# Logits as row-tiled fp32 products, and six of seven fp8 quantisation steps on GpSimd

## The chip, the cores and the metric

The kernel runs as one program on the 8 cores of one Trainium2 chip. Each core computes 8 of the 64 sequences and exchanges nothing with the others; every core holds all the weights. The metric is the device time in microseconds of the slowest core. Five engines of a core matter: TensorE (matmuls, called PE in the profile), VectorE (DVE), ScalarE (ACT), GpSimd (POOL) and SyncE (SP), which issues DMAs. Each runs its own queue in order and waits on semaphores.

## The reference

A sequence has T=128 tokens of D=256 channels. Four layers of a gated state-space tower come first, then one layer of hashed attention, then a linear layer on an input rounded to fp8. What the change touches is in the last two:

```python
# attention: 16 heads of 16 channels, 8 tables of 16 rows = 128 slots
projK   = einsum('bhtd,dp->bhtp', K, planes_T)            # 32 numbers per head and token
logitsK = einsum('bhtlk,kr->bhtlr', tanh(projK)/scale, protos_T)
probsK  = softmax(logitsK, axis=-1)                       # over the 16 rows of each table
bucket_K, bucket_V = probsK^T K, probsK^T V
attn    = softmax(Q bucket_K / sqrt(16));  out = attn bucket_V;  h += out Wo^T + bo
# fp8 layer
x_q  = clip(layernorm(h)/input_scale, -448, 448)
x_dq = x_q.astype(float8_e4m3fn).astype(float32) * input_scale
h   += x_dq (weight_fp8 * weight_scale)^T + bias
```

## The kernel before

**The tower.** `STEPS` = 16 steps (4 layers of 4 groups, each of two sequences) run as a software pipeline until about 218 us. The weights and activations are split into a high and a low fp32r part, and `three` (L1209) makes each product out of three passes. After step 15 come a prologue (`attention_body(-1)`, the tanh of the first projections) and the attention stage.

**The attention stage.** Every engine has an `attention_body(i)`, called for i = 0 to 11, with the order of its own queue written out by hand. In iteration i a sequence b=i gets its logits and table softmax, b=i-1 its buckets and scores, b=i-2 its head outputs, its product with Wo and the residual sum with its statistics, b=i-3 its normalisation and fp8 rounding, b=i-4 the fp8 product's result. `SEQS` is 8, so i=3 is the first iteration with a rounding and i=8 to 11 are the tail that has no new sequence.

**Logits.** Heads are grouped in HC=4 chunks of HQ=4. For chunk c the tile `th_h[:, i, c, :]` holds 4 heads x 32 projected tanh values on the partitions and 128 tokens along the free axis. `protos` is block diagonal: on the 32 rows of head j only columns 128j to 128j+127 are not zero. One product of 128 rows with all 512 columns therefore gives four heads at once in bank `big[c]`, in three fp32r passes. For the split ScalarE computes each tanh twice (`th_f` and `th_h`, L636 and L637), GpSimd subtracts (`rest_of_tanh`, L438, in the odd iterations), and the prologue splits `protos` (L777 on ScalarE, L1191 on VectorE). VectorE takes the maxima (`most_logits`, L933), subtracts them (`shift_logits`, L941), ScalarE exponentiates, VectorE sums (`total`, L949) and inverts (L955), and GpSimd multiplies `e` in four pieces (L448) for the buckets (`buckets`, L1417).

**fp8 rounding.** The seven steps work on 128x256 tiles `v` and `ulp` and all run on VectorE: `scaled(0..2)` (L972 normalise, L976 scale and clip above, L978 clip below) and `rounding(0..3)` (L986 keep the exponent bits, L991 the addend, L993 add, L997 subtract into `qv`). They are strewn between the other VectorE work of the iteration. TensorE transposes `qv` (`turn_input`, L1442), ScalarE copies it (L710), TensorE multiplies (`fp8_layer`, L1431) in the next iteration, VectorE adds (`result`, L1013) to `hb`, which GpSimd made from `h` and the bias (L454), and SyncE stores it.

**TensorE's order** in iteration i: logits(i), buckets(i-1), (turn_norm), turn_scores(i-2, 0), fp8_layer(i-4), scores half 0 (b=i-1), turn_scores 1 and 2, scores half 1, turn_scores 3, projection 0, heads (i-2), projection 1, bucket_turn, the Wo product (i-2), turn_input(i-3), projection kv for i+1. `turn_scores` waits for `share_scores` on GpSimd (L431), j by j.

**GpSimd's order** in iteration i: the four e products (L448), in i=2 and 4 `norm_scale` (L424), hb (L454), in odd i `rest_of_tanh`, share_scores 0 to 3 (L431), rstd2 (L464), in even i xt_bo (L470). After i=3 come the `gains` of the last step (L382, L385).

The scores (L1411) are plain fp32 products of row tiles: 32 rows of `qp` and `bkt` per head, 128x128 output, in two halves of 8 (c = 0..3, two heads j of different rows).

Of the kernel before, what the change touches and what calls it, by code (L numbers as in the profile page):

```python
# [19 lines left out]
ALU = mybir.AluOpType  # L20
# [15 lines left out]
def build(nc, t, out, dims):  # L36
# [4 lines left out]
    TS = 2  # L41
# [14 lines left out]
    with ExitStack() as ctx:  # L56
# [61 lines left out]
        protos_h, protos_l = (uh_all[:, i].rearrange("p m t -> p (m t)")[:, 0:HQ * S] for i in range(2))  # L118
# [13 lines left out]
        th_f = u_all[:, 2].rearrange("p m t -> p (m t)").rearrange("p (s c t) -> p s c t", s=TS, c=HC)  # L132
        th_h, th_l = (win_h[1][:, i, :].rearrange("p (s c t) -> p s c t", s=TS, c=HC) for i in range(2))
# [52 lines left out]
        protos_high, protos_low = sem("protos_high"), sem("protos_low")  # L186
# [3 lines left out]
        th_low = sem("th_low")  # L190
# [103 lines left out]
        with nc.Block() as block:  # L294
# [48 lines left out]
            def _(pool):  # L343
# [82 lines left out]
                def attention_body(i):  # L426
# [7 lines left out]
                    def rest_of_tanh(half):  # L434

                        await_taken(pool, (f"p{half}", i + 1))
                        c = slice(2 * half, 2 * half + 2)
                        nc.gpsimd.tensor_tensor(th_l[:, :, c], th_f[:, :, c], th_h[:, :, c].bitcast(F32),  # L438
                                                ALU.subtract).then_inc(th_low, 1)

                    new_tables = i % 2 and live(i + 1)
# [13 lines left out]
                    if new_tables:  # L455
                        rest_of_tanh(0), rest_of_tanh(1)
# [36 lines left out]
            def _(act):  # L493
# [130 lines left out]
                def attention_body(i):  # L624

                    def take_projection(what):
# [4 lines left out]
                        if kind in ("p0", "p1"):  # L631
# [4 lines left out]
                            nc.scalar.activation(th_f[:, :, c], split, ACT.Tanh)  # L636
                            last = nc.scalar.activation(th_h[:, :, c], split, ACT.Tanh)  # L637
# [138 lines left out]
                act.wait_ge(protos_full, 1)  # L776
                nc.scalar.activation(protos_h, protos[:], ACT.Copy).then_inc(protos_high, 1)  # L777
# [8 lines left out]
            def _(dve):  # L786
# [142 lines left out]
                def attention_body(i):  # L929
# [37 lines left out]
                    def scaled(step):  # L967

                        b = i - 3
                        if step == 0:  # L970
                            dve.wait_ge(rstd2_in, b + 1)
                            ins = nc.vector.tensor_scalar(v, h, mv2[:, 0:1], rstd2[:, 0:1], ALU.subtract, ALU.mult)  # L972
                        else:
                            dve.wait_ge(v_in, 3 * b + step)
                        if step == 1:
                            ins = nc.vector.tensor_scalar(v, v, scal[:, 6:7], FP8_MAX, ALU.mult, ALU.min)  # L976
                        elif step == 2:
                            ins = nc.vector.tensor_scalar(v, v, -FP8_MAX, None, ALU.max)  # L978
                        ins.then_inc(v_in, 1)

                    def rounding(step):

                        b = i - 3
                        if step == 0:
                            dve.wait_ge(v_in, 3 * b + 3)
                            ins = nc.vector.tensor_scalar(ulp.bitcast(U32), v.bitcast(U32), 0x7F800000, None,  # L986
                                                          ALU.bitwise_and)
                        else:
                            dve.wait_ge(quant, 4 * b + step)
                        if step == 1:  # L990
                            ins = nc.vector.tensor_scalar(ulp, ulp, 2.0 ** -6, 1.5 * 2.0 ** 20, ALU.max, ALU.mult)  # L991
                        elif step == 2:
                            ins = nc.vector.tensor_tensor(v, v, ulp, ALU.add)  # L993
                        elif step == 3:
                            if b:
                                dve.wait_ge(q_turned, b)
# [624 lines left out]
```

## Time and profile before

| | |
|---|---|
| median of 3 runs | 382.67 us (382.6 to 386.21) |
| span of the profiled execution, slowest core (5) | 380.9 us |
| spans of the 8 cores | 377.9 to 380.9 us |
| mean granted TensorE clock, 8 cores | 0.970 to 0.981 |
| busy: PE / DVE / ACT / POOL | 333.5 / 325.5 / 273.6 / 261.0 us |
| chain that ended last | PE 47%, DVE 34%, issue 6%, ACT 5%, POOL 5%, DMA 3% |

The profile is of one execution on its slowest core. A line of the chain of waits gives a start, a length and what ran then; it is followed back from the last instruction, at each step to what released it. A line of the timeline gives start, length, engine, source line and operation, what was written and read, how many instructions are merged in it, and in brackets how long the engine had been idle and who ended that. On a merged line the length reaches from the first start to the last end.

### The profile page before, as it was taken

What the parts mean: (1) busy time and instruction counts of PE and PEld (TensorE: products, weight loads), DVE (VectorE), ACT (ScalarE), POOL (GpSimd) and SP (SyncE); (2) the same over time, 40 slices, a digit from 0 to 9 for tenths busy, and PEclk for the clock granted to TensorE, in tenths of its full rate; (3) what the DMA queues carried; (4) which work ended last, traced back from release to release, by engine and by line L of the source; (5) the groups of instructions that cost most, each with busy time, mean ns of one, the idle gap of its engine ahead of it and who ended that gap; (6) DMA issues with size and microseconds to landing.
All of it is one profiled execution on the core that took longest, in us unless ns stands there. A gap on an engine that the chain in (4) does not pass through costs nothing.

```text
span 380.9 us, 8454 instructions; the slowest of 8 cores (377.9 to 380.9 us)
## 1 busy us (share of the span) xinstructions
PE 333.5 (88%) x2968; PEld 308.4 (81%) x2968; DVE 325.5 (85%) x755; ACT 273.6 (72%) x690; POOL 261.0 (69%) x233
## 2 busy tenths in 40 slices
PE   0489899999999999999994999999898979997782
PEld 0379799999999999999994997777777767875671
DVE  0488889999989999999997899699989998989764
ACT  2487977779878788887763554896868686967940
POOL 6433887688887798687796594956595757657521
PEclk9999899999999999999999798999999999999987
DMA  6933042110121111101000000000000000000000
GB/s 122 265 90 98 15 99 71 29 57 23 34 71 31 55 57 35 49 3 55 2 3 0 0 2 3 1 3 2 3 0 15 2 16 1 15 12 5 16 15 28
DMA packets 8474, 13.35 MB, mean 35 GB/s; under 512 B 2032, under 2 KB 4208, under 8 KB 8432
## 3 DMA queue, kind: packets, MB, share of 16 engines
q1 hardware_dynamic: 8048, 11.76, 11.1%
q0 software_dynamic: 384, 1.05, 1.0%
q8 instruction: 24, 0.39, 0.4%
q14 instruction: 18, 0.15, 0.1%
HBM read 11.75 MB, written 1.05 MB: 34 GB/s over the span
## 4 chain that ended last, share of the span: by engine, by line
PE 47%; DVE 34%; issue 6%; ACT 5%; POOL 5%; DMA 3%; DVEq 0%; POOLq 0%
PE bank L1218 25%; PE bank L1279 11%; DVE lmax L933 4%; DVE lsum L949 4%; PE bank L1234 4%; DVE nmx L960 3%; DVE u_all L941 2%; DVE gate_all L941 2%; ACT x_res L670 2%; POOL emb L354 2%; PE bank L1250 2%; PE bank L1252 2%; DMA emb<-in_tok_emb,idx 2%; DVE qv L997 2%; DVE nt L920 2%
## 5 line engine op out<-in xcount | busy, mean ns | idle before, releaser
L861 DVE SCALAR_TENSOR_TENSOR u_all<-bank,par,u_all 128x254 f32<-128x254 f32 (+2 forms) x192 | 77.0, 464 | 1.7 <-ACT u_all L558 1.5
L1218 PE MATMUL bank<-xh,win_h 128*128 128x256 f32 x256 | 54.4, 295 | 1.4 <-ACT xh L511 1.4
L1218 PE MATMUL bank<-xl,win_h 128*128 128x256 f32 x256 | 52.7, 288 | 0.0
L1218 PE MATMUL bank<-xh,win_l 128*128 128x256 f32 x256 | 52.7, 288 | 0.0
L670 ACT ACTIVATE x_res<-bank,nmx 128x128 f32<-128x128 f32 x128 | 45.8, 397 | 5.5 <-DVE nmx L960 5.4
L367 POOL TENSOR_TENSOR ul_all<-u_all,uh_all 128x512 fp32r<-128x512 f32 x32 | 41.4, 1295 | 8.2 <-ACT u_all L577 8.2
L373 POOL TENSOR_TENSOR yl<-u_all,yh 128x512 fp32r<-128x512 f32 x32 | 41.1, 1297 | 4.4 <-ACT yh L519 4.3
L1218 PEld LDWEIGHTS bank<-xh,win_h 128*128 128x128 f32 x256 | 41.2, 198 | 1.9 <-issue 1.8
L1218 PEld LDWEIGHTS bank<-xh,win_l 128*128 128x128 f32 x256 | 41.1, 197 | 0.0
L1218 PEld LDWEIGHTS bank<-xl,win_h 128*128 128x128 f32 x256 | 41.0, 197 | 0.0
L431 POOL TENSOR_TENSOR x_res<-x_res,srec 128x512 f32<-128x512 f32 x31 | 32.4, 1059 | 12.3 <-DVE srec L965 12.3
L1279 PE MATMUL bank<-wo_h,yh 128*128 128x256 f32 x128 | 36.4, 284 | 0.0
L1279 PE MATMUL bank<-wo_l,yh 128*128 128x256 f32 x128 | 36.2, 283 | 0.0
L1279 PE MATMUL bank<-wo_h,yl 128*128 128x256 f32 x128 | 36.2, 283 | 0.0
L361 POOL TENSOR_TENSOR xl<-x_res,xh 128x512 fp32r<-128x512 f32 x15 | 19.5, 1300 | 23.9 <-ACT xh L511 23.9
L558 ACT ACTIVATE u_all<-bank,par 128x256 f32<-128x256 f32 x64 | 32.7, 562 | 2.5 <-PE bank L1218 2.1
L519 ACT ACTIVATE yh<-u_all 128x512 fp32r<-128x512 f32 x32 | 20.0, 626 | 17.6 <-DVE u_all L811 17.6
L576 ACT ACTIVATE uh_all<-u_all 128x512 fp32r<-128x512 f32 x32 | 20.1, 627 | 14.5 <-DVE u_all L861 14.4
L670 ACT ACTIVATION_READ_ACCUMULATOR x_res<-bank,nmx 128x1 f32 x128 | 30.4, 237 | 0.0
L804 DVE SCALAR_TENSOR_TENSOR bank<-u_all,par,bank 128x256 f32<-128x256 f32 x64 | 29.0, 477 | 0.0
L448 POOL TENSOR_TENSOR u_all<-u_all,lrec 128x512 f32<-128x512 f32 x16 | 16.7, 1068 | 17.8 <-DVE lrec L955 17.8
L933 DVE TENSOR_REDUCE lmax<-bank 128x32 f32<-128x512 f32 x32 | 21.4, 678 | 5.1 <-PE bank L1218 5.1
(161 smaller groups left out, 1047.1 us busy)
## 6 DMA issues: line engine op xcount, KB each, us to landing
win_raw<-in_win SPq DMA_DIRECT2D x8, 512.0 KB, 5.7
wo_raw<-in_wo SPq DMA_DIRECT2D x4, 512.0 KB, 3.8
wc_raw<-in_wc SPq DMA_DIRECT2D x8, 128.0 KB, 2.8
out<-zn SPq DMA_DIRECT2D x8, 128.0 KB, 1.7
wb_raw<-in_wb SPq DMA_DIRECT2D x4, 128.0 KB, 4.9
protos<-in_protos SPq DMA_DIRECT2D x32, 0.2 KB
win_raw<-in_wq SPq DMA_DIRECT2D x1, 512.0 KB, 4.1
win_raw<-in_wkv SPq DMA_DIRECT2D x1, 512.0 KB, 4.3
```

The lines of the kernel that those rows point to most:

```text
L367: nc.gpsimd.tensor_tensor(ul[s % 2][:, c], u[s % UB][:, c], uh[s % 2][:, c].bitcast(F32), ALU.subtract).then_inc(u_low, 1)
L373: nc.gpsimd.tensor_tensor(yl[:, c], u[s % UB][:, c], yh[:, c].bitcast(F32), ALU.subtract).then_inc(y_low, 1)
L431: nc.gpsimd.tensor_tensor(e2[:, j], e2[:, j], srec[:, j, :].unsqueeze(2).broadcast_to([P, HC, S]), ALU.mult).then_inc(share_in, 1)
L519: nc.scalar.activation(yh[:, c], u[s % UB][:, c], ACT.Copy).then_inc(y_high, 1)
L558: last = nc.scalar.activation(u[i % UB][:, m], xin[p][:, m % 2], ACT.Identity, bias=par[:, k_par, 16 + m:17 + m], scale=par[:, k_par, 4 * ...
L576: nc.scalar.activation(uh[i % 2][:, c], u[i % UB][:, c], ACT.Silu)
L670: last = nc.scalar.activation(e2[:, j, c, :], big[j][:, c * S:(c + 1) * S], ACT.Exp, bias=nmx[:, j, c:c + 1], accum_out=ssum[:, j, c:c + 1])
L804: nc.vector.scalar_tensor_tensor(hc[p][:, m % 2], u[s % UB][:, m], par[:, s // G, 20 + m:21 + m], hc[p][:, m % 2], ALU.mult, ALU.add).then ...
L861: nc.vector.scalar_tensor_tensor(dst[:, :, n:T], src[:, :, 0:T - n], par[:, k_par, 4 * m + 3 - n:4 * m + 4 - n], dst[:, :, n:T], ALU.mult, ...
L933: nc.vector.tensor_reduce(lmax[:, c, :], big[c][:].rearrange("p (a r) -> p a r", r=R), AX.X, ALU.max).then_inc(lmax_in, 1)
L1218: last = nc.tensor.matmul(outp, l(k), r(k), start=(n == 0), stop=(n == 3 * chunks - 1))
L1279: last = nc.tensor.matmul(z_of(s)[:, j, :], a[:, m, j * T:(j + 1) * T], w[b_][:, m, :], start=False, stop=(m == MC - 1 and n == 2), skip_g ...
```

## The change

Two things are changed, both in the attention stage.

Logits: the tanh is kept once, in fp32 (`th`), and the product is made per head from 32 rows of `th` and the 32x128 block of `protos`, 16 fp32 matmuls in two halves, with head j of chunk c going to bank `big[j]`, columns c. The splits of tanh and of `protos` and their semaphores go. The layout of `e` becomes (j, c) and `buckets` waits once for all four e products.

fp8 rounding: GpSimd runs scaled(0..2) at the head of its iteration and rounding(1..3) right behind hb; VectorE keeps only L986, now `exponents`, placed behind total(0).

```diff
+                    if live(i - 3):
+                        scaled(0), scaled(1), scaled(2)
                     if live(i):
                         for c in range(HC):
...
                         pool.wait_ge(res_in, i - 3)
                         nc.gpsimd.tensor_tensor(hb, h, bias[:], ALU.add).then_inc(hb_in, 1)
-                    if new_tables:
-                        rest_of_tanh(0), rest_of_tanh(1)
+                        rounding(1), rounding(2), rounding(3)
...
+                        if step == 0:
+                            pool.wait_ge(rstd2_in, b + 1)
+                            ins = nc.gpsimd.tensor_scalar(v, h, mv2[:, 0:1], rstd2[:, 0:1], ALU.subtract, ALU.mult)
+                        else:
+                            pool.wait_ge(v_in, 3 * b + step)
+                        if step == 1:
+                            ins = nc.gpsimd.tensor_scalar(v, v, scal[:, 6:7], FP8_MAX, ALU.mult, ALU.min)
+                        elif step == 2:
+                            ins = nc.gpsimd.tensor_scalar(v, v, -FP8_MAX, None, ALU.max)
...
+                        pool.wait_ge(quant, 4 * b + step)
+                        if step == 1:
+                            ins = nc.gpsimd.tensor_scalar(ulp, ulp, 2.0 ** -6, 1.5 * 2.0 ** 20, ALU.max, ALU.mult)
+                        elif step == 2:
+                            ins = nc.gpsimd.tensor_tensor(v, v, ulp, ALU.add)
+                        elif step == 3:
+                            if b:
+                                pool.wait_ge(q_turned, b)
+                            ins = nc.gpsimd.tensor_tensor(qv[:], v, ulp, ALU.subtract)
...
-                            nc.scalar.activation(th_f[:, :, c], split, ACT.Tanh)
-                            last = nc.scalar.activation(th_h[:, :, c], split, ACT.Tanh)
+                            last = nc.scalar.activation(th[:, :, c], split, ACT.Tanh)
...
-                    if live(i - 3):
-                        scaled(0)
                     if live(i):
                         total(0)
+                    if live(i - 3):
+                        exponents()
                     if live(i - 1):
                         most_scores(0)
...
+                        pe.wait_ge(p_in, HQ * b + HQ)
                         for c in range(HC):
-                            pe.wait_ge(p_in, HC * b + c + 1)
...
-                            three(big[c][:], lambda k: th_h[:, i % TS, c, :], lambda k: th_l[:, i % TS, c, :],
-                                  lambda k: protos_h, lambda k: protos_l, 1).then_inc(logits_in, 1)
+                        for half in range(2):
+                            js = (2 * half, 2 * half + 1)
+                            if i == 1:
+                                pe.wait_ge(shifted, js[-1] + 1)
+                            elif i > 1:
+                                pe.wait_ge(es_in, HQ * (i - 2) + js[-1] + 1)
+                            for c in range(HC):
+                                for j in js:
+                                    rows = slice(j * W, (j + 1) * W)
+                                    last = nc.tensor.matmul(big[j][:, c * S:(c + 1) * S], th[rows, i % TS, c, :],
+                                                            protos[rows, j * S:(j + 1) * S], start=True, stop=True)
+                                    if c == HC - 1:
+                                        last.then_inc(logits_in, 1)
```

In the tail VectorE's order becomes, for i=8, most_scores(0), exponents, most_scores(1), most_scores(2), score_reciprocal, most_scores(3), and for i>8 `result` (but for i=9), exponents, heads_low, in i=9 `result`, residual_sum and the statistics.

## Rows read from the trace of the kernel before

**Rows 1.** Length; busy PE, PEld, DVE, ACT, POOL; clock; DMA: tower's end, i=4, i=5.
```profile
201.00:218.60 17.60, 12.53 (x74) 11.87 (x75) 14.12 (x38) 7.40 (x14) 10.31 (x10) 0.81 0.00 0
280.40:300.20 19.80, 18.33 (x185) 15.45 (x184) 18.81 (x41) 13.53 (x48) 13.38 (x15) 1.00 0.02 8
300.20:318.50 18.30, 15.35 (x173) 13.25 (x173) 16.89 (x35) 14.79 (x50) 12.91 (x13) 1.00 0.03 9
```

**Rows 2.** Chain of waits (start, length): a tanh in i=1, fp8 steps in i=3.
```profile
240.30 0.49 ACT win_h L637
...
267.94 0.32 DVE wo_raw L972
...
270.44 0.17 DVE wo_raw L976
...
272.34 0.40 DVE wo_raw L978
...
273.21 0.15 DVE wo_raw L986
...
273.95 0.55 DVE wo_raw L991
...
275.78 0.62 DVE wo_raw L993
...
276.42 1.41 DVE qv L997
```

**Rows 3.** Chain of waits: scaled(0) and total(0) of i=4, end of i=5.
```profile
285.85 1.02 DVE wo_raw L972
286.87 1.13 DVE lsum L949
...
314.52 1.41 DVE qv L997
316.42 2.10 PE bank L1218 x9
```

**Rows 4.** Timeline of GpSimd in i=4 and i=5.
```profile
284.08 1.28 POOL L382 TENSOR_TENSOR xt<-xt,gain 128x512 f32<-128x512 f32 x1
285.44 1.28 POOL L385 TENSOR_TENSOR xt<-xt,shift 128x512 f32<-128x512 f32 x1
...
296.33 0.71 POOL L424 TENSOR_TENSOR rstd<-var,half_neg 128x2 f32<-128x2 f32 x1 [2.30 <-DVE var L912]
...
303.68 1.27 POOL L470 TENSOR_TENSOR xt<-xt,bo 128x512 f32<-128x512 f32 x1
...
311.39 2.13 POOL L448 TENSOR_TENSOR u_all<-u_all,lrec 128x512 f32<-128x512 f32 x2 [0.69 <-DVE lrec L955]
313.48 0.73 POOL L454 TENSOR_TENSOR wo_raw<-wo_raw,bias 128x256 f32<-128x256 f32 x1
```

**Rows 5.** Groups by line, GpSimd: count, busy us, mean ns, idle.
```profile
L349 POOL MEMSET planes<- 128x256 f32 x1 | 0.3, 302 | 0.0
L346 POOL TENSOR_SCALAR_AFFINE_SELECT ident<-ident 128x128 f32<-128x128 f32 x1 | 0.3, 288 | 0.2 <-POOL ident L344 0.2
```

**Rows 6.** Timeline: transposes after a gap, logits of i=6, a half of scores.
```profile
209.60 1.09 PE L1361 MATMUL bank<-ident,nt 128*128 128x128 f32 x4 [3.60 <-DVE nt L920]
...
317.64 2.90 PE L1218 MATMUL bank<-uh_all,win_h 128*128 128x512 f32 x12
...
353.34 1.16 PE L1411 MATMUL bank<-wc_raw,emb 32*128 32x128 f32 x16
...
354.53 0.69 DVE L960 TENSOR_REDUCE nmx<-bank 128x4 f32<-128x512 f32 x1 [0.33 <-PE bank L1411]
```

**Rows 7.** Chain of waits in the tail.
```profile
369.41 0.85 POOL wo_raw L454
...
371.75 0.56 POOL rstd L464
...
375.76 0.70 PE bank L1448 x2
...
378.18 0.48 DVE zn L1013
```

More of the change, by code:

```diff
@@ L432, in share_scores, with scaled, rounding @@
                                                 ALU.mult).then_inc(share_in, 1)
[L434 to L441, printed above, removed]
+                    def scaled(step):
+                        b = i - 3
+                        if step == 0:
[7 more added lines that the diff above has]
+                            ins = nc.gpsimd.tensor_scalar(v, v, -FP8_MAX, None, ALU.max)
+                        ins.then_inc(v_in, 1)
+                    def rounding(step):
+                        b = i - 3
+                        pool.wait_ge(quant, 4 * b + step)
[7 more added lines that the diff above has]
+                            ins = nc.gpsimd.tensor_tensor(qv[:], v, ulp, ALU.subtract)
+                        ins.then_inc(quant, 1)
+                    if live(i - 3):
+                        scaled(0), scaled(1), scaled(2)
                     if live(i):
@@ L965, in score_reciprocal, with exponents @@
                         nc.vector.reciprocal(srec[:, j, :], ssum[:, j, :]).then_inc(srec_in, 1)
-                    def scaled(step):
+                    def exponents():
                         b = i - 3
[L970 to L996, printed above, removed]
-                            ins = nc.vector.tensor_tensor(qv[:], v, ulp, ALU.subtract)
-                        ins.then_inc(quant, 1)
+                        dve.wait_ge(v_in, 3 * b + 3)
+                        nc.vector.tensor_scalar(ulp.bitcast(U32), v.bitcast(U32), 0x7F800000, None,
+                                                ALU.bitwise_and).then_inc(quant, 1)
                     def heads_low():
@@ L1056, in attention_body @@
                         result()
-                        most_scores(0), scaled(0), most_scores(1)
-                        scaled(1), scaled(2), rounding(0)
-                        most_scores(2), score_reciprocal(i - 1, 0), rounding(1)
-                        most_scores(3), rounding(2), rounding(3)
+                        most_scores(0), exponents(), most_scores(1), most_scores(2), score_reciprocal(i - 1, 0), most_scores(3)
                         score_reciprocal(i - 1, 1)
@@ L1077, in attention_body @@
                         if live(i - 3):
-                            scaled(1), scaled(2), rounding(0), rounding(1), rounding(2)
+                            exponents()
                         if live(i - 2):
@@ L1082, in attention_body @@
                             result()
-                        if live(i - 3):
-                            rounding(3)
                         if live(i - 2):
@@ L1099, in attention_body @@
                         result()
-                    if live(i - 3):
-                        scaled(0)
                     if live(i):
                         total(0)
+                    if live(i - 3):
+                        exponents()
                     if live(i - 1):
@@ L1108, in attention_body @@
                         total_reciprocal(0)
-                    if live(i - 3):
-                        scaled(1)
                     if live(i - 1):
@@ L1132, in attention_body @@
                         score_reciprocal(i - 1, 0)
-                    if live(i - 3):
-                        rounding(2), rounding(3)
                     if i % 2 == 0 and i > 0 and live(i + 2):
@@ L1189, in _ @@
                 y_sum(STEPS - 1, 0), y_sum(STEPS - 1, 1), y_sum(STEPS - 1, 2), y_gate(STEPS - 1, 0), y_sum(STEPS - 1, 3)
-                dve.wait_ge(protos_high, 1)
-                nc.vector.tensor_tensor(protos_l, protos[:], protos_h.bitcast(F32), ALU.subtract
-                                        ).then_inc(protos_low, 1)
                 y_gate(STEPS - 1, 1)
```

37 lines of the change are left out of this document (9 added, 28 removed).

## The prediction

> **What bounds the kernel now.** I read the busy table, then the chain of waits, then the attention stage by iterations, then GpSimd's own timeline. The tower of layers ends near 218 us and the diff hardly touches it. From there eight sequences pass through a software pipeline, one new sequence per iteration i, each iteration starting at its first lmax. VectorE is busy for 18.81 of 19.80 us in i=4 and 16.89 of 18.30 in i=5; GpSimd only for 13.38 and 12.91 [rows 1]. The seven fp8 steps of one sequence lie on the chain of waits at L972 to L997 and cost VectorE 0.32 + 0.17 + 0.40 + 0.15 + 0.55 + 0.62 + 1.41 = 3.62 us in i=3 [rows 2]. Read so, VectorE is the bound and six of the seven steps, 3.47 us, leave it.
>
> The chain says something more. It leaves VectorE at the last step, qv, and goes through TensorE (transposes of qv, the kv projection, the first logits) back to VectorE's first lmax: qv from 314.52 to 315.92, then TensorE from 316.42 to 318.52 [rows 3]. TensorE takes its queue in order: `turn_input` waits for qv, and behind it stand `project(kv)` and the next iteration's logits. So qv is a gate of the ring, and what counts is when GpSimd delivers it, not only how much VectorE sheds.
>
> **Prices on GpSimd.** The trace has no tensor_scalar on GpSimd. Steps L993 and L997 are two-input tensor_tensor of 128x256, as is hb: 0.73 us (313.48) [rows 4]. A step that waits for the one ahead on its own engine starts 0.08 late: 284.08 + 1.28 = 285.36, the next at 285.44 [rows 4]. For one input X, the nearest rows: a memset of 128x256 takes 302 ns, an affine select of 128x128 288 ns, so between 0.29 and 0.58 at twice the columns [rows 5]. The bounds are 0.30 (memset, no input) and 0.73 (hb, two inputs). I take X = 0.5, towards the upper end of the affine select's, since it reads one input, as these steps do. Then scaled(0..2) last 3X + 0.16 = 1.7 us, and rounding(1..3) last X + 2 x 0.81 = X + 1.62 = 2.12 us.
>
> The Trainium skill, "GPSIMD Engine Reference", section "Engine selection", says elementwise work belongs on VectorE, GpSimd being about twice as slow with two inputs and roughly at line rate with one. By it the two-input steps lean the same way in the trace, though less (0.73 for hb on GpSimd against 0.62 for L993 on VectorE), and X would be near the lower bound; what that gives is the second rival.
>
> **Part 1, logits.** Removed: 12 matmuls of 512 columns, 2.90 us from 317.64; the first lmax follows at 318.52, 0.88 after their start [rows 3, 6]. Added: 16 of the shape that the scores have (32 rows, 128x128), in two halves. A half of scores starts at 353.34 and releases nmx at 354.53, 1.19 us [rows 6]; the second half follows about 1.05 later. TensorE sheds some 0.8 us, but the first lmax comes 1.19 - 0.88 = 0.3 us later behind the same start. Where TensorE sets the start of an iteration this part alone costs 0.3. The new waits (both tanh halves, all of y_full and z_normed in front of i=0) are met before 217.64; es_in for j=3 at i>1 is met during the kv projection. ScalarE loses one tanh in two, 0.49 each [rows 2], 0.98 per odd iteration. In i=1 these stand on the chain (exp_scores(2) is behind them on ScalarE, VectorE waits for it), so -1.0. In i=0, +0.2. GpSimd loses rest_of_tanh in i=1, 3 and 5, which balances the rounding ahead of share_scores there. The splits of `protos` cost nothing today (both engines wait there), so nothing is won. The single wait of `buckets` is met, as they run an iteration later; in i=7 they run in the same one, start 0.66 later at most and are covered by the earlier lrec below.
>
> **Part 2, an ordinary iteration, i=5.** GpSimd ends xt_bo at 303.68 + 1.27 = 304.95 [rows 4], the three scaled steps at 306.7, before VectorE wants to run `exponents` (about 307.1): no stall. VectorE drops 0.32 + 0.17 + 0.40 and keeps 0.15 earlier in its queue, so lrec for the last two e products comes 0.74 us sooner: they start at 311.39 - 0.74 = 310.65 and hb at 313.48 - 0.74 = 312.74. Behind hb stand rounding(1..3): 312.74 + 0.73 + 2.12 = 315.6 for qv, against 315.92 today [rows 3, 4]. Minus 0.35, and the logits give back 0.3: -0.1, rounded. i=3 is alike (-0.1). In i=6 today's qv is shorter than the 1.41 of i=5, and the same sum gives 0. So the 3.5 us that VectorE sheds turn into VectorE idle: the ring is then lrec, e products, hb, rounding, transposes, kv, logits.
>
> **i=4 is worse.** GpSimd has `gains` (284.08 to 286.72) ahead of scaled(0). The scaled steps end at 286.72 + 1.7 = 288.4, while VectorE, rid of the first step (285.85, 1.02 long), starts total(0) at 285.85 and is ready for `exponents` 1.13 later, at 287.0 [rows 3]. It waits 1.5 us and everything after it in its queue too. Further on, norm_scale (296.33 today, waiting for VectorE's variance) now has hb and the three roundings queued behind it [rows 4]. The variance comes earlier by what L993 and L997 take ahead of it (0.62 for the first alone [rows 2]; I take 0.7, an estimate, as heads_low ahead of both is held by ScalarE): 295.6 + 0.67 + 0.73 + 2.12 = 299.1 for qv, which VectorE had done today before its statistics. From qv's end to the logits TensorE needs 317.64 - 315.92 = 1.72, then 1.19, so the next lmax is at 302.0 instead of 300.2 [rows 1]: +1.8.
>
> **The tail, i=7 to 11.** No projection covers anything. Three places. In i=7 rounding stands ahead of share_scores, so rstd2 and `scaled` of i=8 start some 0.5 later; in i=8 `exponents` waits for them ahead of most_scores(1), which holds ScalarE's exp_scores(1) and heads_high: the W_o product comes 0.8 later, an estimate. In i=9, rstd2 of the last sequence, issued at 371.75 today [rows 7], stands behind hb and rounding of the one before: hb at 369.41 + 0.8 = 370.2, then 0.73 + 2.12: 373.05, which is 0.5 more than the 0.8. In i=10, from rstd2 to the last transposes takes 375.76 - 371.75 = 4.0 us today; then 0.55 + 1.7 to 375.3, hb waits for result(6), which needs 378.18 - 375.76 = 2.4 us from its transposes (375.5) [rows 7], then 0.73 + 2.12: 378.35. Against 375.76: +2.6.
>
> **Sum.** +0.2 - 1.0 - 0.1 + 1.8 - 0.1 + 0 + 2.6 = +3.4 us on a span of 380.9, so 384.3. The median of the runs, 382.67, lies 1.8 above that span: 386.1.
>
> **Rivals.**
> 1. *Steps as dear as two-input ones*, X = 0.73. Each scaled step and rounding(1) adds 0.23. i=4: four of them in series, +0.9; i=3, 5, 6: the rounding and a stall of `exponents`, +1.4 together; the tail: four in series in each of i=8, 9, 10, 12 x 0.23 = 2.8, and a stall of 0.6 in i=7. Together +5.7: 391.8. For it: two arithmetic stages and a scalar operand per partition. Chance 0.2.
> 2. *Line rate*, X = 0.30, the memset's row. The same places shrink: i=4 by 4 x 0.2 = 0.8, i=3, 5, 6 by 0.2 each, the tail by half of its twelve (ScalarE's queue takes over), 1.2: 386.1 - 2.6 = 383.5. The page "GPSIMD Engine Reference" of the Trainium skill speaks for this one. Chance 0.17.
> 3. *The clock falls.* In i=4 TensorE has nothing from the end of W_o (near 296) to 299.1. In the stretch 201 to 218.6 it sat idle for 3.60 us, four transposes then took 1.09, and the granted clock averaged 0.81, 1.2 GHz for part of it; in i=4 and 5 it is 1.00 [rows 1, 6]. Of the 1.72 + 1.19 us above some 2.4 is matmul time, which doubles at the lower level: +2.4, 388.5, more if other iterations follow. Against it: today's gaps of a microsecond leave the clock at 1.00. Chance 0.17.
> 4. *Faster: VectorE's relief comes through.* If the e products, hb and roundings on GpSimd run so quickly that qv is 1 us sooner in i=3, 5, 6 and i=4's gate vanishes, VectorE's own work is the bound again and 5 iterations win 1 to 2 us each: about 376. It decides where rounding(1..3) lasts under some 1.1 us, half my 2.12; against it stands hb's row, as two of the three have its shape, 1.46 alone. Chance 0.06.
> The forecast keeps 0.4.
>
> **How the numbers follow.** About 1% (3.8 us) is what a measurement can tell from no change here. The forecast's own spread is 383.5 to 388.5; it lies 0.4 below the bound of 386.5, so I count 0.23 as same and 0.17 as slower. Rival 2 is same (0.17), rivals 1 and 3 slower (0.37), rival 4 faster. Faster 0.06, same 0.4, slower 0.54. The range of 8 in 10 takes in rivals 1 to 3 with their ends: 381.8 to 392.5.
>
> **What would show it.** In the changed profile: tensor_scalar on GpSimd near 0.5; VectorE busy down by some 25 us, but not the span, with idle ahead of its first lmax released by TensorE in every iteration; TensorE idle ahead of the transposes of qv, released by GpSimd; `exponents` in i=4 waiting 1.5 for GpSimd; i=5 still 18.3 long, i=4 21.6; the last transposes 5 us after the last rstd2. I am wrong if iterations fall to 16 or 17 us, or if GpSimd's steps lie outside 0.3 to 0.73.

## The result and the profile after

The changed kernel takes 410.81 us (median of 4 runs, 409.9 to 429.04) against 382.63 us of the kernel before in the same comparison: 1.0708 times as long, 95% interval 1.0654 to 1.0762. The forecast was 386.1 with a range of 381.8 to 392.5. The direction was right, the size was not: +28.2 us instead of +3.4, above the whole range. The 429.04 is a slow execution, in which the cores of one die ran some 4 to 5% longer at a lower granted clock; ratios here leave such executions out.

The page of the profile after, busy times and the granted clock over the span, then the chain by engine:

```profile
span 408.1 us, 8741 instructions; the slowest of 8 cores (403.9 to 408.1 us)
...
PE 336.5 (82%) x3128; PEld 313.5 (77%) x3128; DVE 304.0 (74%) x706; ACT 270.0 (66%) x681; POOL 294.5 (72%) x273
...
PEclk9999899999999999999969969998986999969685
...
PE 50%; POOL 19%; DVE 17%; issue 6%; ACT 4%; DMA 2%; POOLq 0%; DVEq 0%
```

VectorE did shed 325.5 - 304.0 = 21.5 us of work. GpSimd's busy time grew by 294.5 - 261.0 = 33.5 us, net of `rest_of_tanh`, which it lost, and its share of the chain went from 5% to 19%. Five of the six moved steps by line, and hb (L472), GpSimd, behind 240 us (busy, mean ns, idle in front):

```profile
L435 POOL TENSOR_SCALAR wo_raw<-wo_raw,mv,rstd 128x256 f32<-128x256 f32 x8 | 9.9, 1234 | 0.4
L439 POOL TENSOR_SCALAR wo_raw<-wo_raw,scal 128x256 f32<-128x256 f32 x8 | 9.2, 1147 | 0.8
L449 POOL TENSOR_SCALAR wo_raw<-wo_raw 128x256 f32<-128x256 f32 x8 | 8.6, 1072 | 1.0 <-DVE wo_raw L985 0.5
L441 POOL TENSOR_SCALAR wo_raw<-wo_raw 128x256 f32<-128x256 f32 x8 | 6.9, 858 | 0.7
L472 POOL TENSOR_TENSOR wo_raw<-wo_raw,bias 128x256 f32<-128x256 f32 x8 | 5.8, 730 | 1.4 <-DVE zn L1001 1.4
L455 POOL TENSOR_TENSOR qv<-wo_raw 128x256 f32<-128x256 f32 x8 | 5.8, 728 | 0.6
```

The four steps with one tensor input take 0.86 to 1.23 us. They cost more than the two-input steps of the same size, and all four lie above the forecast's upper bound of 0.73. One ordinary iteration, i=5, in the chain of waits after (start, length, what ran):

```profile
314.35 1.23 POOL wo_raw L435
...
315.68 1.16 POOL wo_raw L439
...
316.91 0.87 POOL wo_raw L441
...
317.80 0.29 DVE wo_raw L985
...
321.49 2.08 POOL u_all L466 x2
323.57 0.70 POOL wo_raw L472
...
324.36 1.07 POOL wo_raw L449
...
326.32 0.73 POOL qv L455
...
327.10 0.44 PE bank L1415 x2
327.53 1.40 PE bank L1185 x6
328.93 1.14 PE bank L1439 x19
330.07 0.73 DVE lmax L947 x2
```

The ring, that is the loop of waits that leads from one iteration's first lmax to the next, is the one that the forecast described from the e products on. It is longer by a piece in front: scaled(0..2), from 314.35 to 317.78, now gate `exponents` on VectorE, which stands ahead of the maxima of the scores and of the reciprocals in VectorE's queue. The next table is worked out from the timelines: from the first lmax of one iteration to that of the next, in us, and from the last iteration's first lmax to the end ("tail"). Each row is one core's execution, the slowest except where said.

| | i=0 | 1 | 2 | 3 | 4 | 5 | 6 | tail |
|---|---|---|---|---|---|---|---|---|
| before | 11.1 | 15.5 | 17.3 | 18.0 | 19.7 | 18.4 | 17.7 | 44.7 |
| after | 11.7 | 16.0 | 17.2 | 20.6 | 25.7 | 20.6 | 19.4 | 58.6 |
| logits part alone | 11.7 | 16.1 | 17.3 | 18.2 | 19.6 | 18.5 | 18.0 | 46.6 |
| fp8 part alone | 11.6 | 15.5 | 17.2 | 20.1 | 24.8 | 20.2 | 19.8 | 57.9 |
| after, 112 columns | 11.7 | 16.0 | 17.2 | 18.8 | 22.6 | 18.8 | 18.1 | 51.3 |
| after, exponents late (core 1) | 11.7 | 16.0 | 17.3 | 18.8 | 22.4 | 19.1 | 18.5 | 56.4 |
| after, tail on VectorE | 11.7 | 16.1 | 17.3 | 20.5 | 25.6 | 20.5 | 19.4 | 48.4 |
| both (core 1) | 11.7 | 16.0 | 17.3 | 18.8 | 22.4 | 19.1 | 18.5 | 45.4 |
| last two steps alone | 11.0 | 16.6 | 17.3 | 17.5 | 18.6 | 17.9 | 17.2 | 46.0 |

So the loss lies in i=3 to 6 (+12.5 us) and in the tail (+13.9), where the fp8 steps run, and hardly in front of them. The cores enter the attention stage some 2 to 3.5 us apart in every kernel; that scatter is in each span and not in this table.

### The profile page after: what moved, and what is told of

It reads as the page before. It is cut to its first block, busy times and chain, and to the rows that moved or that the text cites. A ratio compares the mean times of both kernels' runs of the same rounds, so it can differ in the third digit from the quotient of the medians.

```text
span 408.1 us, 8741 instructions; the slowest of 8 cores (403.9 to 408.1 us)
## 1 busy us (share of the span) xinstructions
PE 336.5 (82%) x3128; PEld 313.5 (77%) x3128; DVE 304.0 (74%) x706; ACT 270.0 (66%) x681; POOL 294.5 (72%) x273
## 4 chain that ended last, share of the span: by engine, by line
PE 50%; POOL 19%; DVE 17%; issue 6%; ACT 4%; DMA 2%; POOLq 0%; DVEq 0%
PE bank L1185 25%; PE bank L1246 10%; PE bank L1201 3%; DVE lmax L947 3%; POOL wo_raw L435 2%; DMA emb<-in_tok_emb,idx 2%; POOL wo_raw L439 2%; DVE lsum L963 2%; PE bank L1217 2%; PE bank L1219 2%; POOL wo_raw L449 2%; POOL emb L350 2%; DVE gate_all L955 2%; PE bank L1439 2%; PE bank L1234 2%
## 5 line engine op out<-in xcount | busy, mean ns | idle before, releaser
L686 ACT ACTIVATE x_res<-bank,nmx 128x128 f32<-128x128 f32 x128 | 45.4, 384 | 16.1 <-DVE nmx L974 16.0
L357 POOL TENSOR_TENSOR xl<-x_res,xh 128x512 fp32r<-128x512 f32 x15 | 19.6, 1306 | 24.3 <-ACT xh L528 24.3
L536 ACT ACTIVATE yh<-u_all 128x512 fp32r<-128x512 f32 x32 | 20.1, 627 | 18.3 <-DVE u_all L825 18.3
L686 ACT ACTIVATION_READ_ACCUMULATOR x_res<-bank,nmx 128x1 f32 x128 | 28.7, 224 | 0.0
L1378 PE MATMUL bank<-wc_raw,emb 32*128 32x128 f32 x256 | 19.5, 292 | 6.8 <-DVE u_all L955 4.4
```

The source lines that it names most:

```text
L536: nc.scalar.activation(yh[:, c], u[s % UB][:, c], ACT.Copy).then_inc(y_high, 1)
L686: last = nc.scalar.activation(e2[:, j, c, :], big[j][:, c * S:(c + 1) * S], ACT.Exp, bias=nmx[:, j, c:c + 1], accum_out=ssum[:, j, c:c + 1])
```

## The experiments

**The two parts apart.** First the logits part alone, with the fp8 steps left on VectorE, and no other edit than the diff's own lines on `th`, `protos`, the logits loop and `buckets`.

> The logits part alone; the seven fp8 steps stay on VectorE as before. Theory A (the loss is the price of tensor_scalar on GpSimd and the ring behind it): this part costs next to nothing, +0.2 in i=0, at most 1.0 less in i=1, 0.3 more in each of the two or three iterations that TensorE starts, so 382.6 plus or minus 1.5. Rival B (the row-tiled fp32 products cost TensorE its clock, as i=1 of the changed kernel shows slow projections from 237 to 242 us): i=1 is again 16.0 us long, the clock is below that of before in several iterations, and the time is 386 to 392.

386.29 us, ratio 1.0096 (1.0077 to 1.0116). It costs 3.9 us where the first theory had it cost nothing; the size is the rival's. Then the fp8 part alone, on the old logits:

```diff
+                    if live(i - 3):
+                        scaled(0), scaled(1), scaled(2)
                     if live(i):
                         ...
                         nc.gpsimd.tensor_tensor(hb, h, bias[:], ALU.add).then_inc(hb_in, 1)
+                        rounding(1), rounding(2), rounding(3)
```

> The fp8 part alone; the logits stay three fp32r passes and GpSimd keeps rest_of_tanh, behind the roundings. Theory A: nearly the whole loss, 408 to 413 us: the forecast ring with X = 1.08 in place of 0.5. rest_of_tanh adds 2.9 us to GpSimd in i=1, 3, 5 in front of share_scores, which is a few us more. Rival B: clearly less than the changed kernel, under 403.

407.15 us, ratio 1.0655 (1.0633 to 1.0676), so +24.7, a little under the first theory's bounds and above all that the rival allowed. 3.9 + 24.7 = 28.6, against the 28.2 of the whole change: the parts add up, and six sevenths of the loss is the fp8 part.

**Shorter steps.** The changed kernel with the four one-input steps on 112 of their 256 columns; it leaves out the remaining columns of v and ulp. One of the four, the others alike:

```diff
-                            ins = nc.gpsimd.tensor_scalar(v, h, mv2[:, 0:1], rstd2[:, 0:1], ...)
+                            ins = nc.gpsimd.tensor_scalar(v[:, 0:112], h[:, 0:112], mv2[:, 0:1], rstd2[:, 0:1], ...)
...
```

> The changed kernel, but the four tensor_scalar steps on GpSimd compute only the first 112 of 256 columns (the rest of v and ulp is left as it was, so the fp8 result is not the reference's). That makes them near the 0.5 us that the forecast assumed. Theory A: the forecast's other terms hold, and the time is near 386.1 us, 384 to 389. Rival: the sum had other errors too (clock, the tail), and the time stays above 391. If a tensor_scalar of 112 columns takes far more than 0.5 us, its price is mostly fixed.

```profile
L435 POOL TENSOR_SCALAR wo_raw<-wo_raw,mv,rstd 128x112 f32<-128x112 f32 x8 | 6.0, 752 | 0.4
...
L439 POOL TENSOR_SCALAR wo_raw<-wo_raw,scal 128x112 f32<-128x112 f32 x8 | 5.3, 667 | 0.8
...
L449 POOL TENSOR_SCALAR wo_raw<-wo_raw 128x112 f32<-128x112 f32 x8 | 4.7, 592 | 0.9 <-DVE wo_raw L985 0.2
...
L441 POOL TENSOR_SCALAR wo_raw<-wo_raw 128x112 f32<-128x112 f32 x8 | 4.0, 498 | 0.7
```

395.96 us, ratio 1.0355 (1.033 to 1.038). The steps now take 0.63 us on average, inside the forecast's bounds, and 14.9 of the 28.2 us come back. Yet 396 is not the 384 to 389 expected, and lies above the rival's 391. These steps are still 0.13 us dearer than the forecast's 0.5. At the same rate, 14.9 us for 1.08 - 0.63 = 0.45, that would be another 4 (an estimate), so the price stands for some 19 of the 24.7 us by which the forecast was short. Some 5 to 6 us lie in other places, which the next runs look for.

**The last two steps alone.** The kernel before with only the two tensor_tensor steps (L993, L997) moved to GpSimd, right behind the e products and ahead of hb, in iterations 3 to 7. VectorE's first step gets one more wait, for the last of the sequence ahead.

```diff
...
                             nc.gpsimd.tensor_tensor(ev, ev, rv, ALU.mult).then_inc(p_in, 1)
+                    if live(i - 3) and i < SEQS:
+                        last_rounding()
...
```

> The kernel before, with only the last two roundings (tensor_tensor, 0.73 us on GpSimd) moved to GpSimd, right behind the e products and ahead of hb, in i=3 to 7; scaled(0..2), the exponent step and rounding(1) stay on VectorE, and so does everything in the tail. Theory A (qv is the gate of the ring): qv comes at 13.7 instead of 15.1 to 15.8 us into the iteration, the transposes then wait for the Wo product instead, each of i=3 to 7 is some 0.5 to 0.8 shorter: 378.5 to 380.5 us. Rival C (VectorE's busy time is the bound): VectorE sheds 5 x 2.0 us, so up to 10 us less, 373. Rival D: the port or the new waits take it back, 382 to 384.

380.69 us, ratio 0.9953 (0.9938 to 0.9969). This one beats the kernel before, by half a per cent, and lies just past the upper end of the first theory's 378.5 to 380.5: i=3 to 6 take 17.5, 18.6, 17.9 and 17.2 us, 2.6 less together, and i=7 gives nothing (tail 44.6 on six cores, 46.0 on the other two). Moving work to GpSimd is no loss in itself. Two cheap steps right where the ring comes by gain a little; four dear ones in front of it lose much.

**The wait of `exponents`.** The changed kernel, one call moved:

```diff
                         total(0)
-                    if live(i - 3):
-                        exponents()
                     ...
                         most_scores(3)
+                    if live(i - 3):
+                        exponents()
```

> The changed kernel with VectorE's step of the exponents moved from ahead of the maxima of the scores to behind the last of them (iterations 3 to 7); nothing else. Theory A: VectorE's wait for GpSimd's third step (3.21 us in iteration 4, 1.26 in iteration 6 of the changed kernel) holds back the maxima, the reciprocals and so the e products. Without it GpSimd starts the e products right behind its third step: its idle 1.47 us of iteration 4 goes, some 1.5 us less in each of iterations 3 to 6; and TensorE's idle stretch of 4.11 us in iteration 4 shrinks below 1.5 us, so that the granted clock stays at 1.00 there and gives back another 2 to 4 us. Time 401 to 404 us, iteration 4 below 22 us. Theory B: the ring is set by GpSimd's own queue (three steps ahead of the products, two behind them) and the wait is only where VectorE spends it: time 408 to 411, iteration 4 over 24 us.

403.14 us, ratio 1.0524 (1.0488 to 1.056): 7.7 us less than the changed kernel, as the first theory had it, and 1.5 us less in i=5. Iteration 4 came to 22.3 to 22.5 us on five cores and 23.2 to 23.4 on three, above the "below 22" expected, and the clock that was to stay at 1.00 fell. The timeline of this run, GpSimd and then TensorE in i=4 of core 6, one of the three:

```profile
289.45 4.17 POOL L466 TENSOR_TENSOR gate_all<-gate_all,lrec 128x512 f32<-128x512 f32 x4
```

```profile
297.95 0.69 PE L1415 MATMUL bank<-ident,qv 128*128 128x128 f32 x2 [3.94 <-POOL qv L455]
298.29 2.06 PE L1185 MATMUL bank<-win_h,win_l 128*128 128x512 f32 x4
```

The four e products now run in one piece, right behind the scaled steps, with norm_scale, hb and the roundings behind them without a pause, and TensorE waits 3.94 us for qv (3.93 on core 1, with 22.4). GpSimd's queue is the bound of this iteration, and the gap in TensorE, with the lower clock behind it, has moved from the heads' products to the transposes.

**The tail's steps back on VectorE.** The changed kernel with all seven steps on VectorE in iterations 8, 9 and 10 only, in the order of the kernel before (`if live(i - 3) and i < SEQS` around both groups on GpSimd). VectorE's first step there also waits for the last of the sequence ahead.

> The changed kernel with all seven fp8 steps back on VectorE for the last three sequences' steps only (iterations 8, 9 and 10, behind the last full iteration), in the order of the kernel before; iterations 3 to 7 stay as changed. Theory A: the 12 us by which the stretch behind the last full iteration is longer than with the logits part alone (58.6 against 46.6 us) are GpSimd's slower steps in the chain of those iterations: the stretch falls to 46 to 48 us and the time to 398 to 400. Theory B: a part of it comes from iteration 7, whose late steps are handed on: the stretch stays over 51 us, the time over 403.

400.44 us, ratio 1.047 (1.0449 to 1.0491), tail 48.4: both numbers at or just past the upper end of the first theory's bounds, and under the rival's. 10.4 us come back. What the last sequence's steps cost in the chain of waits of the changed kernel:

```profile
394.52 0.72 POOL qv L455
395.25 0.54 POOL rstd L481
...
395.88 1.24 POOL wo_raw L435
...
399.34 0.82 DVE wo_raw L985
...
402.98 0.70 PE bank L1415 x2
```

From rstd2 to the transposes 402.98 - 395.25 = 7.7 us, against 4.0 before [rows 7]; and the rstd itself waited for the qv of the sequence ahead on the same engine.

**Both edits together.**

> The changed kernel with both edits tried alone before: the exponents' step behind the last maximum of the scores (alone 403.14 us, 7.7 less than the changed kernel), and the last three sequences' steps on VectorE (alone 400.44, 10.4 less). Theory A: the two losses lie in different stretches and add up: 392 to 394 us, with the stretch behind the last full iteration at 47 to 49 us, and what is left over the logits part alone (386.29) is the fp8 input that is late at the end of iterations 3 to 6, mostly iteration 4. Theory B: they are one loss seen twice: 397 to 401.

390.86 us, ratio 1.0198 (1.0175 to 1.0221), 1.1 under the first theory's 392 to 394. 19.95 us come back, where the two alone gave 7.67 + 10.37 = 18.0. They are two losses, not one seen twice. The tail of 45.4, under the 47 to 49 expected, shows that a part of the 48.4 came from iteration 7, where `exponents` still held VectorE. What is left over the logits part alone is 390.86 - 386.29 = 4.6 us. In the table i=3 to 6 hold +0.6, +2.8, +0.6, +0.5 = 4.5, and the tail is 1.2 shorter than there; the rest is scatter of the cores' starts and of executions.

**What the clock costs.** TensorE in the changed kernel's i=4, by timeline, and the granted clock of the same stretches (length, busy by engine, clock, DMA):

```profile
291.94 0.40 PE L1185 MATMUL bank<-win_l,win_h 128*128 128x256 f32 x2
296.44 1.94 PE L1486 MATMUL bank<-pe_t,bkv 128*32 128x128 f32 x32 [4.11 <-issue]
```

```profile
292.00:296.00 4.00, 0.33 (x3) 0.13 (x2) 2.58 (x5) 1.65 (x9) 2.44 (x4) 1.00 0.00 0
296.00:300.00 4.00, 3.56 (x41) 3.21 (x42) 3.06 (x7) 2.83 (x11) 3.01 (x3) 0.57 0.02 4
```

Behind 4.11 us of idle the clock is at its lower level (1.2 GHz) for most of the next four, and the products that take 1.08 us at 2.4 GHz take 1.94. Products of the identity by itself, whose result nobody reads, were put into that gap (14, below) and into the next one, ahead of the transposes of qv (10, left out below), of i=4 alone:

```diff
+                        if i == 4:
+                            await_taken(pe, ("bucket_turn", b))
+                            pe.wait_ge(n_low, min((i - 1) // TS + 1, G - 1) + 1)
+                            pe.wait_ge(h_in, b)
+                            for k in range(14):
+                                nc.tensor.matmul(heads_bank(b)[:, 0:P], ident[:], ident[:], start=True, stop=True)
                         await_taken(pe, ("turn", 3, b))
...
```

> The changed kernel with such products put into iteration 4 alone: 14 (some 3.0 us) into TensorE's idle stretch of 4.11 us ahead of the heads' products, and 10 (some 2.1 us) into the one of 2.77 us ahead of the turning of the fp8 input. They do no work of the kernel. Theory A: the clock granted from 296 to 300 us (0.57) and from 306 to 312 us (0.5 to 0.8) fell because TensorE had stood idle, and cost iteration 4 some 3 us (buckets 1.94 for 1.08 us, half the logits 2.06 for 1.14, the kv projection's first part 1.18 for 1.09 and its last not hidden): with the filler iteration 4 goes from 25.7 to 22 to 23.5 us and the time to 407 to 408.5. Theory B: iteration 4 is set by GpSimd's and VectorE's waits and the slower TensorE is hidden behind them: iteration 4 stays over 25 us, the time at 410 to 412.

```profile
292.17 3.29 PE L1486 MATMUL bank<-ident 128*128 128x128 f32 x28
296.37 1.08 PE L1496 MATMUL bank<-pe_t,bkv 128*32 128x128 f32 x32 [0.91 <-ACT pe_t L676]
```

409.18 us; all of 296 to 312 us at 1.00; i=4 24.1 on every core instead of 24.4 to 25.8 us. Neither theory's numbers fit. The clock follows the idle stretches, as the first said, but its price in i=4 is 0.3 us on three cores and at most 1.6 to 1.7 on the others, and in the whole time hardly clear of noise (408.45 to 410.0 over the executions against 409.9 to 411.0). The likely reason, from the timeline, is that most of the slower TensorE was hidden behind GpSimd's queue. The same in the logits part alone, 6 such products in i=1 and 14 in i=7. Without them:

```profile
351.70 1.34 PE L1406 MATMUL bank<-u_all,win_raw 128*32 128x128 f32 x32 [3.46 <-POOL u_all L436]
352.97 1.22 PE L1198 MATMUL bank<-wo_h,wc_h 128*128 128x256 f32 x4
```

> The logits part alone, with products of the identity by itself whose result nobody reads put ahead of TensorE's wait for all four e products of a sequence: 6 in iteration 1 (some 1.3 us in an idle stretch of 1.44) and 14 in iteration 7 (some 3.0 us in an idle stretch of 3.46). They do no work of the kernel. Theory A: in iteration 7 the idle stretch lets TensorE's granted clock fall (0.57 in the four us behind it), and this is a part of what the single wait costs: with the filler the 12 products of the output projection take 2.0 us again instead of 3.3, and the stretch behind the last full iteration goes from 46.6 to 45.2 or less; in iteration 1, where a second idle stretch of 1.87 us follows, little or nothing. Time 384.6 to 385.4. Theory B: the clock doesn't depend on the idle stretch, or the end is set by ScalarE and VectorE there: the stretch stays 46.3 to 46.9 and the time 386 to 387.

With them:

```profile
347.19 3.29 PE L1403 MATMUL bank<-ident 128*128 128x128 f32 x28
350.72 1.08 PE L1408 MATMUL bank<-u_all,win_raw 128*32 128x128 f32 x32 [0.25 <-POOL u_all L436]
351.73 0.74 PE L1198 MATMUL bank<-wo_h,wc_h 128*128 128x256 f32 x4
```

384.51 us, 1.8 less than the logits part alone, ratio 1.0057 (1.0041 to 1.0072); the tail is 44.2 us on six cores and 45.3 to 45.4 on two, not 46.6 to 47.0. In the kernel before, half of these products ran at 346.28, and the others behind two shorter gaps:

```profile
348.09 0.43 PE L1426 MATMUL bank<-u_all,win_raw 128*32 128x128 f32 x8 [1.17 <-POOL u_all L448]
349.15 0.42 PE L1426 MATMUL bank<-u_all,win_raw 128*32 128x128 f32 x8 [0.64 <-POOL u_all L448]
```

So the single wait of `buckets` in i=7 turns them into one gap of 3.46 us, and the fallen clock behind it is nearly half of what this part costs. In i=1 nothing changed. What happens there the traces show. VectorE's work is the same to 0.01 us until a reciprocal of the scores, for which it waits 3.65 us instead of 2.83. ScalarE does save its tanh, but the second one now has to wait for TensorE's projection:

```profile
243.48 0.60 ACT L622 ACTIVATE u_all<-bank 128x512 f32<-128x512 f32 x1 [1.70 <-PE bank L1198]
```

TensorE has stood idle for 1.87 us ahead of the scores on seven of the cores (0.3 to 1.04 before). From 9 to 12 us into i=1 its granted clock is 0.50 to 0.64 on these, with i=1 15.75 to 16.07 us long, and 0.81 on the eighth with 15.32; before it is 0.88 to 1.00 with 15.5 on all. So by these traces the clock of the projections, not the tanh, sets i=1 here; no run tried it apart.

**A version that beats both?** The last-two-steps kernel (380.69) with such products in five more gaps of TensorE.

> The kernel before with only the last two roundings on GpSimd (as in the run of them alone, 380.69 us) and, besides, products of the identity by itself that nobody reads in TensorE's idle stretches: 14 ahead of the first attention iteration (idle 3.60 us, granted clock 0.81 and 0.76 behind it), 3 and 2 ahead of the two halves of the scores of iteration 1 (idle 1.05 and 0.64), 5 and 2 among the buckets of iteration 7 (idle 1.18 and 0.64, after which the cores 1 and 4 show 0.59 and 0.70 and end last), 6 and 18 ahead of the last two turnings of the fp8 input (idle 1.5 to 2.0 and 4.46). Theory A: the clock falls after idle stretches and costs the slowest core some 2 to 3 us: time 377 to 379.5. Theory B: where the clock falls, TensorE's work is hidden behind VectorE or ScalarE, or the fillers delay as much as they save: 380 to 382.

380.87 us, ratio 0.9939 (0.9926 to 0.9953). The mean granted clock rises from 0.970-0.983 to 0.990-1.000, and the time doesn't move: the rival's number was right, and mostly by its second half, that the products delay as much as they save. The tail is 44.3 to 44.6 us on all cores; the 46.0 of two cores, with the clock at 0.70 on core 4 from 344 to 348 us, are gone. In exchange i=0 to 2 together take 44.4 to 45.4 us instead of 44.3 to 44.9. On the cores with 44.6 the tail wins 0.3 at most, so there the lower level had cost next to nothing. The simpler kernel, without these products, is the one to keep.

**Prices by themselves.** 30 GpSimd instructions behind the end of the kernel before, each waiting for the one ahead, nothing else running.

> The kernel before with 30 extra GpSimd instructions behind its last one, each waiting for the one before it: at 128, 256 and 512 columns, twice each, a tensor_tensor, a tensor_scalar with one operation and an immediate (the maximum), with two operations and immediates, with one pointer, and with two pointers. They compute nothing of the kernel. Theory A: a tensor_scalar costs GpSimd a fixed part and so much per column, as the 112 and 256 columns of the earlier run say (752 and 1234 ns, 498 and 858 ns: 3.3 ns a column for two operations, 2.5 for one): at 512 columns 2.09, 2.00, 1.93 and 1.50 us for the four forms, and more than a tensor_tensor of the same size at every width. Theory B: the length is a matter of the instruction, not of the columns, or the prices in the changed kernel were those of a port shared with VectorE: at 256 columns under 0.75 us here, and at 512 under 1.5.

By line and width (busy, mean ns, idle):

```profile
L504 POOL TENSOR_TENSOR x_res<-x_res 128x256 f32<-128x256 f32 x2 | 1.4, 723 | 0.2
L506 POOL TENSOR_SCALAR x_res<-x_res 128x256 f32<-128x256 f32 x2 | 1.7, 850 | 0.2
L508 POOL TENSOR_SCALAR x_res<-x_res 128x256 f32<-128x256 f32 x2 | 2.1, 1068 | 0.2
L510 POOL TENSOR_SCALAR x_res<-x_res,scal 128x256 f32<-128x256 f32 x2 | 2.3, 1142 | 0.2
L512 POOL TENSOR_SCALAR x_res<-x_res,mv,rstd 128x256 f32<-128x256 f32 x2 | 2.4, 1222 | 0.2
...
L504 POOL TENSOR_TENSOR x_res<-x_res 128x512 f32<-128x512 f32 x2 | 2.5, 1262 | 0.2
L506 POOL TENSOR_SCALAR x_res<-x_res 128x512 f32<-128x512 f32 x2 | 3.0, 1489 | 0.2
...
L512 POOL TENSOR_SCALAR x_res<-x_res,mv,rstd 128x512 f32<-128x512 f32 x2 | 4.2, 2075 | 0.2
```

At 256 columns: 0.72 us (two inputs, one operation), 0.85 (one input, one operation), 1.07 (two operations, immediates, that is constants in the instruction), 1.14 (one pointer, that is one scalar operand per partition), 1.22 (two pointers); at 512: 1.26, 1.49 and, for two pointers, 2.08. The first theory had said 2.09 and 1.50, which fits; the rival's 0.75 at most for a tensor_scalar at 256 columns does not. These are the prices of the changed kernel to 0.01 us, so they were GpSimd's own, not those of a busy machine.

## Why the prediction was wrong

- **The ring.** Right. It was read from the chain of waits [rows 3]: qv gates transposes, kv projection and next logits; VectorE's relief turns into idle, each iteration's first lmax is released by TensorE. In the chain after it is there piece by piece, and the fourth rival (the relief comes through) is refuted in its strength; as a mechanism it shows only in the run of the last two steps, where 2.6 us are won in i=3 to 6.
- **The price of a one-input step, X = 0.5, bounds 0.30 and 0.73.** This is the step that failed first, and it carries most of the miss. Measured 0.86 to 1.23, mean 1.08, outside the 0.3 to 0.73 that the forecast had named as a sign of being wrong. The bounds came from a memset and an affine select [rows 5] below and a two-input add [rows 4] above, as if the second input were what costs. On GpSimd a second operation of a tensor_scalar adds 0.22 us (0.85 to 1.07 at 256 columns), a pointer 0.07 to 0.08, and even one operation on one input costs more than the two-input add (0.85 against 0.72). The first rival, X = 0.73, points the right way and is too small; carried on by its own slope (5.7 us for 0.23, an estimate) to 1.08 it gives 400.5. The run with 112 columns has a steeper slope, 14.9 us for 0.45, as the stalls below come with the price. Of the missing 10 us about 5 lie in i=3 to 6, 3 in the tail and 2 in i=0 to 2, by the same count against the table; they are the next points. The second rival, line rate, is refuted. By the Trainium skill, "GPSIMD Engine Reference", section "Engine selection", one-input work is roughly at line rate there; the runs show the contrary for tensor_scalar in fp32: 1.23 us for L435, against 0.40 for the same step on VectorE with GpSimd idle (0.32 of it in the chain [rows 2]).
- **i=5, "no stall".** scaled(0..2) took 3.43 us, not 1.7, and ended 1.3 us behind the moment at which VectorE wanted `exponents`. So i=3 to 6, costed at a stall only in i=4, have one each (1.6, 3.2, 1.3 and 1.3 us): moving the call behind the maxima gave 7.7 us back. With X right, the forecast's own working would have shown it, as 304.95 + 3.4 is later than 307.1. i=3 came to +2.6, i=5 to +2.2, i=6 to +1.7 where -0.1, -0.1 and 0 were forecast.
- **i=4, +1.8.** The places were right (gains ahead of scaled, norm_scale ahead of the roundings); +6.0 was measured on the slowest core: 3.2 us of wait for `exponents` instead of 1.5, the roundings 2.7 instead of 2.1, and the clock, at most 1.6. What is left in GpSimd's queue with both edits made, +2.8 against the logits part alone, no run took apart.
- **The third rival, the clock.** It does fall, but ahead of the heads' products as well as ahead of the transposes, and costs 1.7 us at most in i=4 instead of 2.4, so it was no alternative to the first rival: both happened. What spoke against it, that gaps of a microsecond leave the clock at 1.00, did not hold even before: from 6 to 9 us into i=1 all cores show 0.50 to 0.55, behind gaps of at most 1.04 and 0.64 us.
- **The tail, +2.6.** Measured +13.9; the largest mis-sized term, and mostly the price once more. The first rival counts twelve steps in series and a stall; with X = 1.08 these add 12 x 0.58 and 1.5, together 11.1 (an estimate), the logits part adds 1.9, and 0.9 remains. Restoring the three last iterations gave 10.4 back, and with `exponents` late besides the tail was at 45.4. The forecast took each place at X = 0.5 and let ScalarE and TensorE cover most of the first two. In the chain after, nothing covers them: the steps of all three sequences stand in it, e.g. 372.31 to 379.35, ahead of the share_scores for which TensorE waits.
- **The logits part.** Forecast near zero over i=0 and 1 and +0.3 where TensorE starts an iteration; alone it costs 3.9. +0.1 and +0.3 in i=3 and i=6 are there. Two steps failed. The single wait of `buckets` in i=7, "covered by the earlier lrec", is a gap of 3.46 us with the lower clock behind it (tail +1.9). And the two tanh less in i=1, -1.0, brought +0.6, as the wait for TensorE's projection at the lower clock took their place. In i=0, +0.6 instead of +0.2, VectorE's work is the same but for one instruction, the first half of `nt`: 0.36 us before and 1.06 in the logits part alone, beside GpSimd's e products. It comes 8.16 to 8.17 us after the first lmax instead of 8.25 to 8.27. Before, the two cores on which it also comes at 8.16 have 0.98, and i=0 11.6 us long.

## What to carry to other kernels

Bound a moved step's cost by what it computes, not by how many tensors it reads: on GpSimd here the kind of instruction, its number of operations and its pointer operands told more than a second input did. Where the only prices in a trace are those of other instruction kinds, the range has to reach past them, and a chain that holds the step four times multiplies the error. Look in the taking engine's queue for the first consumer behind the moved steps: a call placed late enough (`exponents` behind the maxima) and a drain left on the old engine were worth 20 of the 28 us.

## What the runs showed of the hardware

- **GpSimd by form and width.** From the 256 and 512 columns: (1.26 - 0.72) / 256 = 2.1 ns a column for a two-input add, 2.5 for one operation on one input, (2.08 - 1.22) / 256 = 3.3 for two operations. VectorE needs 0.40 us for the whole of the last at 256 columns.
- **The two engines get in each other's way.** `exponents` alone takes 0.29 us on VectorE (317.80, 390.38). At 399.34, 0.06 us after GpSimd's hb had started, it takes 0.81, until 0.15 us behind hb's end:

```profile
399.34 0.81 DVE L985 TENSOR_SCALAR wo_raw<-wo_raw 128x256 uint32<-128x256 uint32 x1 [1.14 <-POOL wo_raw L441]
```

```profile
399.28 0.72 POOL L472 TENSOR_TENSOR wo_raw<-wo_raw,bias 128x256 f32<-128x256 f32 x1
```

The same pair stands at 375.77 and 375.70. The Trainium skill, "Advanced Engine Details and Errata", section "GPSIMD Details", says that GpSimd shares a read and a write interface with VectorE, in conflict with VectorE's two-port modes and with its instructions that read two inputs from SBUF; the trace agrees in that L997 below, with two such inputs, suffers. For `exponents`, with one input, 0.5 us is lost too; in which mode it runs no run shows. The trace of the kernel before shows the same over all eight sequences. L972 takes 0.40 or 0.41 us in the six where GpSimd stands idle and 0.81 and 1.10 in the two where it works; the 1.02 in i=4 [rows 3] is this, beside the gains. L997, with two inputs, takes 0.42 or 0.43 in the four iterations in which no GpSimd instruction runs as it starts, the last one among them, and 1.15 to 1.40 in the other four:

```profile
375.28 0.42 DVE L997 TENSOR_TENSOR qv<-wo_raw 128x256 f32<-128x256 f32 x1
```

Where one runs, L972 and `exponents` end 0.15 us behind it and L997 0.29. The sums `lsum` (L949) take 1.16 to 1.21 either way. So a part of the 3.6 us that the chain of waits charges to the fp8 steps in i=3 [rows 2], about a microsecond of L997 alone, is VectorE waiting for GpSimd, and not work that could be moved.
- **A fuller clock without a faster kernel.** 0.99 to 1.00 instead of 0.97 to 0.98, and the time of the last-two-steps kernel stays where it was, as the products put in cost about what they win.
